# Decoder layer with top-2 experts: proj_b folded away, 14/14 routing groups, ranks ahead of the residual, counts by tile

## The diff under test

1. `proj_b` is no longer added to `x` on VectorE. It is added to v's bias (the probabilities sum to one), and the first layer norm's variance is corrected: minus the variance of `proj_b` as the statistics of `x` and the covariance go in, by four one-column matmuls per quad and one VectorE instruction per round.
2. The groups are 14 and 14 tiles, in 15 and 15 pieces instead of 16 and 14. The border lies within quad 3.
3. The rank matmuls and `pick`, `row_all`, `ridx` come ahead of the attention's residual and the statistics, instead of behind them. A scatter waits for its own tile of `xn`.
4. `qsum` is gone: ranks and counts take one matmul per earlier tile.
5. Group 1's counts and tables are computed in the pipeline's steps 8 and 9, group 0's places one piece earlier, and combinations move in the order of VectorE. The last quad's gathers, combinations and stores go tile by tile.

```diff
-GROUP_QUADS = [range(4), range(4, ROUTED)]
+GROUP_TILES = [range(14), range(14, ROUTED * TQ)]
+GROUP_END = [(ts[-1] // TQ) for ts in GROUP_TILES]
...
 @block.sync
+            for j in range(TQ):
+                t = (ROUTED - 1) * TQ + j
+                sp.wait_ge(last_done, j + 1)
+                sp.dma_start(out[:, t, :], xres[:, t, :]).then_inc(res_out, 16)
...
 @block.gpsimd
-                pool.wait_ge(xn_done, q + 1)
-                pool.wait_ge(ridx_done, q + 1)
                 for t in range(q * TQ, (q + 1) * TQ):
+                    if t % TQ == 0:
+                        pool.wait_ge(ridx_done, q + 1)
+                    pool.wait_ge(xn_done, t + 1)
...
 @block.vector
             def split_value_bias():
+                dve.tensor_tensor(bias_rows[:, :], bv_rows, projb_t, ALU.add).then_inc(bias_rows_done, 1)
...
             def norm_aggr(i):
+                if lo == 0:
+                    last.then_inc(aggr_done, 1)
+                    dve.wait_ge(aggr_done, i + 1)
+                    dve.wait_ge(cov_ps, i + 1)
+                    last = dve.scalar_tensor_tensor(mv[:, 0, :, 1], mv[:, 0, :, 1], projb_mv[:, 1:2], co_ps,
+                                                    ALU.subtract, ALU.add)
...
-            add_proj_bias(0)
+            dve.bn_stats(projb_stats[:, :], projb_t).then_inc(projb_step, 1)
+            dve.bn_aggr(projb_mv[:, :], projb_stats[:, :]).then_inc(projb_step, 1)
+            dve.tensor_scalar(projb_cov[:, :], projb_c, projb_mv[:, 0:1], 2.0 / D, ALU.subtract, ALU.mult)
...
             for i, p, b, d, a in steps():
                 ... (nmr)
+                if d is not None and d < ROUTED:
+                    dve.wait_ge(rank_ps, d + 1)
+                    ... (pick, row_all, ridx)
                 ... (rinv, xres: the residual)
-                if a is not None:
-                    add_proj_bias(a)
-                    last = norm_stats(a, 0)          (this stood ahead of the residual)
-                ... (rank_ps wait, pick)
+                if d == GROUP_END[0]:
+                    counts(0)
+                if d == GROUP_END[1]:
+                    counts(1)
+                if a is not None:
+                    last = norm_stats(a, 0)
                 norm_stats(b, 1)
-                ... (row_all, ridx, qsum)
+                if d == GROUP_END[1]:
+                    chunk_ends(1)
+                    chunk_tables(1)
             dve_copy(6)
-            counts(1)
+            table_to_sbuf(1)
             dve_copy(8)
-            chunk_ends(1)
             gates(0, tiles(ROUTED))
             dve_copy(10)
-            chunk_tables(1)
-            dve_copy(12)
-            table_to_sbuf(1)
+            row_shifts(0)
             gate_sums(0, tiles(ROUTED))
             expert_weights_last()
-            dve_copy(14)
-            row_shifts(0)
+            dve_copy(12)
             row_shift_sums(0)
             chunk_places(0)
+            dve_copy(14)
...
 @block.tensor
+            def covariances(q):
+                pe.wait_ge(x1T_done, q + 1)
+                wait(pe, mv_done, q)
+                for j in range(TQ):
+                    t = q * TQ + j
+                    last = pe.matmul(co_ps[:, j:j + 1], xT[:, t * P:(t + 1) * P], projb_cov[:, :], start=True, stop=True)
+                last.then_inc(cov_ps, 1)
+            def ranks(d):        # now behind the transposes of prob and ahead of probs @ v
+                pe.matmul(rk_ps, ones_b[0:33, :], region_b[0:33, :]...to_broadcast([33, TQ, E]), start=True, stop=False)
+                for t in range(d * TQ):          # the earlier tiles of the same group
+                    pe.matmul(rk_ps[:, lo:hi, :], fours_b[:, :],
+                              osum[:, t:t + 1, :].to_broadcast([P, hi - lo, E]), start=False, stop=False)
+                pe.wait_ge(osum_done, d + 1)
+                ... (the quad's own tiles as before, within a group)
-                    for q in range(GROUP_QUADS[group_of(d)][0], d):
-                        pe.matmul(rk_ps, fours_b[:, :], qsum[:, q:q + 1, :].to_broadcast([P, TQ, E]), ...)
```

More of the change, by code:

```diff
@@ L121, in decoder_layer @@
         r_T = prep[:, D + 1 + S:D + 1 + S + E]
+        bias_rows = sb("bias_rows", [P, D])
+        projb_stats = sb("projb_stats", [P, 6])
+        projb_mv = sb("projb_mv", [P, 2])
+        projb_cov = sb("projb_cov", [P, 1])
         bv_high = sb("bv_high", [P, D], bf16)
@@ L281, in decoder_layer @@
         half_done, res_done = sem("half_done"), sem("res_done")
+        last_half_done, last_done = sem("last_half_done"), sem("last_done")
+        yg_last = [[sem(f"yg_last{j}_{k}") for k in range(TOPK)] for j in range(TQ)]
         xn_last_ps, xn_last_done, w_two_done, w_last_done = (
@@ L317, in where, with group_of_tile @@
                 return g, m - PAIRS[g], 0
[L318 to L321 removed]
+            return g, m // 2, m % 2
+        def group_of_tile(t):
+            return 0 if t in GROUP_TILES[0] else 1
         def loads_of(n):
@@ L347, in wait_copied @@
         def wait_copied(eng, n):
[L349 to L352, removed]
+            if by_vector(n):
+                eng.wait_ge(xcT_dve_done, sum(by_vector(m) for m in range(n + 1)))
             else:
-                eng.wait_ge(xcT_act_done, (n - FRONT_PIECES) // 2 + 1)
+                eng.wait_ge(xcT_act_done, sum(not by_vector(m) for m in range(n + 1)))
         def t_bank(n):
@@ L425, in _ @@
                     load(n)
-            for q in [*range(4), NQ - 1, *range(4, ROUTED)]:
+            for q in [*range(4), NQ - 1, *range(4, ROUTED - 1)]:
                 if q < ROUTED:
@@ L477, in _ @@
                                                 xn[:, t, :], None).then_inc(scat[g], 16)
[L478 to L483, removed]
+            for g in range(NGRP):
+                pool.wait_ge(yidx_done, g + 1)
+                for s in range(RING):
+                    pool.wait_ge(y_out[s], stores_of(s, GROUP_PIECES[g][-1] + 1))
+                for q in range(ROUTED - 1):
+                    for k in range(TOPK):
+                        for t in range(q * TQ, (q + 1) * TQ):
+                            if t in GROUP_TILES[g]:
+                                pool.indirect_dma_start(yg[:, t, k, :], None, yrows[g],
+                                                        bass.IndirectOffsetOnAxis(ap=yidx[:, t, k:k + 1], axis=0)
+                                                        ).then_inc(yg_in[q][k], 16)
+            for j in range(TQ):
+                t = (ROUTED - 1) * TQ + j
                 for k in range(TOPK):
[L485 to L488, removed]
+                    pool.indirect_dma_start(yg[:, t, k, :], None, yrows[1],
+                                            bass.IndirectOffsetOnAxis(ap=yidx[:, t, k:k + 1], axis=0)
+                                            ).then_inc(yg_last[j][k], 16)
         @block.scalar
@@ L562, in _ @@
                         t = d * TQ + j
-                        last = act.activation(xn[:, t, :], xres[:, t, :], ACT.Identity,
-                                              bias=nmr[:, j:j + 1], scale=rstd[:, 1, i * TQ + j:i * TQ + j + 1])
-                    last.then_inc(xn_done, 1)
+                        act.activation(xn[:, t, :], xres[:, t, :], ACT.Identity, bias=nmr[:, j:j + 1],
+                                       scale=rstd[:, 1, i * TQ + j:i * TQ + j + 1]).then_inc(xn_done, 1)
+                if i == NQ:
+                    put(0)
+                    put(1)
                 if i == NQ + 1:
@@ L582, in _ @@
                     act.activation(xnT[:, :], pN[:, :], ACT.Copy).then_inc(xnT_done, 1)
+                if b is not None:
+                    act.wait_ge(logit_ps, b + 1)
+                    act.activation(logit[:, tiles(b), :], lg_ps, ACT.Copy).then_inc(logit_done, 1)
                 if p is not None:
@@ L588, in _ @@
                     norm_root(i + 1)
-                if b is not None:
-                    act.wait_ge(logit_ps, b + 1)
-                    act.activation(logit[:, tiles(b), :], lg_ps, ACT.Copy).then_inc(logit_done, 1)
+                if i == NQ:
+                    put(2)
             def scale_dense(e):
@@ L601, in scale_dense @@
                 last.then_inc(dense_scaled, 1)
-            for n in range(5, ALL_PIECES):
+            for n in range(FRONT_PIECES + 1, ALL_PIECES):
+                if n == GROUP_START[1]:
+                    act_copy(n + (n + 1) % 2)
                 if n % 2 == 1 and n + 2 in GROUP_PIECES[where(n)[0]]:
                     act_copy(n + 2)
-                if n == GROUP_START[1]:
-                    act_copy(n + 1)
                 put(n)
-                if n == 7:
+                if n == 6:
                     act.wait_ge(lin_done, 1)
                     act.activation(lexp[:, tiles(ROUTED), :], lexp[:, tiles(ROUTED), :], ACT.Exp).then_inc(lexp_done, 1)
-                if n == 14:
+                if n == 10:
                     act.wait_ge(xn_last_ps, 1)
```

(151 more changed lines are left out.)

67 lines of the change are left out of this document (30 added, 37 removed).

## The computation

```python
def layer(x, ctx):
    # linear attention: every sequence is one block of 64, the context before it is zero,
    # so this branch leaves only its bias
    x = x + proj_b
    q = layernorm(x) @ Wq.T + bq; k = ctx @ Wk.T + bk; v = ctx @ Wv.T + bv
    x = x + softmax(q @ k.T / sqrt(128)) @ v          # per batch, 64 x 64 scores
    xn = layernorm(x)
    logits = xn @ router_w.T                          # 32 experts
    rw = softmax(logits); vals, idx = top_k(rw, 2)
    return x + sum over the two: vals * (xn @ expert_weights[idx])
```

## Where the time went without the edit

| what | us |
|---|---|
| median of 3 runs | 200.09 |
| lowest, highest | 199.47, 203.24 |
| the profiled execution, and its span | 201.01, 199.2 |
| VectorE busy | 146.6 (74%) |
| TensorE busy | 143.8 (72%) |
| GpSimd busy | 114.0 (57%) |
| ScalarE busy | 103.6 (52%) |

### Its profile

How to read it: one execution, slowest core, us unless ns; L and a number is a source line. 1 busy time by engine, 2 the same in 40 slices (tenths; PEclk the granted TensorE clock), 3 DMA queues, 4 the chain that set the end, 5 groups by cost and what they waited for, 6 DMA issues and landing times.

```text
span 199.2 us, 4127 instructions
## 1 busy us (share of the span) xinstructions
PE 143.8 (72%) x1218; PEld 125.5 (63%) x1218; DVE 146.6 (74%) x648; ACT 103.6 (52%) x260; POOL 114.0 (57%) x134
## 2 busy tenths in 40 slices
PE   0796897968778489959899499681897986990000
PEld 0475675656657278859899399581897976990000
DVE  0987999999999958856458669208559999999720
ACT  2376888797878365364766425534244562562000
POOL 7000007777777777777710038777777777787710
PEclk9999999999999957996999969999599996998555
DMA  5699999941111138789778989986543323222520
GB/s 176 175 292 368 378 405 381 393 185 56 53 53 58 54 129 230 238 245 306 250 276 267 309 256 259 348 288 212 161 155 84 81 53 92 56 53 92 163 76 0
DMA packets 25062, 38.37 MB, mean 193 GB/s; under 512 B 3888, under 2 KB 11344, under 8 KB 25040
## 3 DMA queue, kind: packets, MB, share of 16 engines
q1 hardware_dynamic: 16800, 22.55, 34.8%
q0 software_dynamic: 3584, 7.35, 12.4%
q10 hardware_dynamic: 4656, 8.21, 11.2%
HBM read 20.27 MB, written 17.83 MB: 191 GB/s over the span
## 4 chain that ended last, share of the span: by engine, by line
DVE 27%; PE 22%; POOL 16%; issue 10%; SPq 8%; DMA 6%; ACT 6%; POOLq 1%; ACTq 1%; DVEq 0%
POOL yg L486 16%; SPq L419 5%; DVE stats L743 4%; PE pPT L1038 4%; DVE xres L905 3%; DMA xc<-xrows 3%; PE pN L1038 2%; DMA pack_a<-in_pack_a 2%; PE pV L1038 2%; DVE idx L853 2%; PE pO L1076 2%; DVE xres L736 2%; DVE xres L805 2%; DVE mv L750 1%; PE pXQ L995 1%
## 5 line engine op out<-in xcount | busy, mean ns | idle before, releaser
L475 POOL DMA_INDIRECT xrows<-xn,ridx x56 | 54.3, 969 | 41.9 <-DVE ridx L922 26.4
L486 POOL DMA_INDIRECT yg<-yrows,yidx x56 | 55.9, 999 | 33.1 <-issue 16.8
L1038 PE MATMUL pPT<-W_all,xcT 128*128 (+1 forms) x88 | 14.4, 316 | 5.8 <-DVE xcT L814 4.8
L805 DVE SCALAR_TENSOR_TENSOR xres<-yg,gate,xres 128x128 f32<-128x128 f32 x56 | 15.7, 345 | 3.7 <-DMA yg<-yrows,yidx 3.1
L1038 PEld LDWEIGHTS pPT<-W_all,xcT 128*128 128x128 f32 x88 | 13.0, 227 | 6.6 <-DVE xcT L814 5.0
L563 ACT ACTIVATE xn<-xres,nmr,rstd 128x128 f32<-128x128 f32 x32 | 13.2, 482 | 1.9 <-DVE nmr L884 1.5
L743 DVE BATCH_NORM_STATS2 stats<-xres 128x6 f32<-128x128 f32 x64 | 13.9, 279 | 0.3
L526 ACT ACTIVATE yc<-pPT 128x512 f32<-128x512 f32 x11 | 6.5, 593 | 14.1 <-PE pPT L1038 13.7
L794 DVE TENSOR_TENSOR xres<-xres,scaled_y 128x512 f32<-128x512 f32 x16 | 11.1, 693 | 2.3 <-ACT scaled_y L599 1.0
L1076 PE MATMUL pO<-v,probT 128*128 128x129 f32 x48 | 8.2, 310 | 4.8 <-ACT probT L552 4.8
L1038 PE MATMUL pV<-W_all,xcT 128*128 128x128 f32 (+1 forms) x80 | 10.7, 277 | 0.0
(11 more groups left out here) (182 smaller groups left out, 384.5 us busy)
## 6 DMA issues: line engine op xcount, KB each, us to landing
yrows<-yc ACTq DMA_DIRECT2D x30, 256.0 KB, 4.0
xrows<-zeros SPq DMA_DIRECT2D x2, 2048.0 KB, 20.0
xc<-xrows SPq DMA_DIRECT2D x16, 256.0 KB, 3.9
xc<-xrows SPq DMA_DIRECT2D x56, 64.0 KB
out<-xres SPq DMA_DIRECT2D x8, 256.0 KB, 2.1
xrows<-xn,ridx POOLq DMA_INDIRECT x56
yg<-yrows,yidx POOLq DMA_INDIRECT x56, 2.6
ctxT<-in_ctx_T SPq DMA_DIRECT2D x3, 256.0 KB, 3.9
```

Source lines behind the costliest of these rows:

```text
L475: pool.indirect_dma_start(xrows[g], bass.IndirectOffsetOnAxis(ap=ridx[:, t, k:k + 1], axis=0), xn[:, t, :], None).then_inc(scat[g], 16)
L486: pool.indirect_dma_start(yg[:, t, k, :], None, yrows[g], bass.IndirectOffsetOnAxis(ap=yidx[:, t, k:k + 1], axis=0)).then_inc(yg_in[q][k], 16)
L805: last = dve.scalar_tensor_tensor(xres[:, t, :], yg[:, t, k, :], gate[:, t, k:k + 1], xres[:, t, :], ALU.mult, ALU.add)
L1038: last = pe.matmul(y_bank(n)[:, j * D:(j + 1) * D], xcT[n % 4][:, j * P:(j + 1) * P], W_all[:, ds(cols[j], D)], start=True, stop=True)
```

## On the chip

Change in run time: +6.5%.

The changed kernel took 213.89 us (median of 4 runs, 212.11 to 215.90) against 200.82 us before: ratio 1.0645, 95% interval 1.0507 to 1.0783. It is slower by 13 us, where 6 us less were forecast. A ratio leaves disturbed runs out (one of these four), so it can differ a little from the quotient of two medians. The two profiled executions, 212.11 us after the change and 201.01 before it, lie 11.1 us apart.

What follows compares the result with a forecast made beforehand. GpSimd's back-to-back gathers were taken to bound the end, their start hanging on the VectorE-bound front and group 0's pieces. Gathers 4.6 us earlier plus 1.3 us of tail gave 5.9 us, so 194.2 us, range 190.5 to 198.0.

Steps and rivals of the forecast that it cites:

- The end is bound by GpSimd: End of kernel: 56 gathers back to back, one per 1.28 us, number and pace unchanged; their start, plus the tail, decides.
- A step is VectorE's: Front, gapless VectorE, step about 8.6 us: loses 0.61 and 0.27, gains about 0.2 and 0.4; about 3 us net.
- the other terms: Before the gathers: one piece less 1.3 us, table work out about 1, steps 8 and 9 about 1 back; tail 1.3.
- Group 1's table work in steps 8 and 9: Front's steps 8 and 9: the table work taken out of group 0's pieces takes about 1 us back there.
- One piece less and the tables out of group 0's pieces: Group 0's pieces before the gathers: one piece less gives 1.3 us, table work out about 1, about 1 taken back.
- The tail: Kernel's end: one multiply-add instead of four and a store of one tile instead of four, about 1.3 us less.
- The strongest way to the other side: Front: early ranks hold up both engines, over 1 us more per step; gathers at 120, time 202; no chance of its own.

## Review

### Why the prediction was wrong

Forecast were 194.2 us and a gain of 6 us; measured were 213.9 us against 200.8, a ratio of 1.0645.

**The main cause.** The change moved the front's limit from VectorE to TensorE. A step is counted here from one residual (VectorE's addition of a quad's attention to `x`) to the next. Before the change a front step was 8.8 us of VectorE work almost without gaps. After it, a step runs over TensorE and takes 10.3 us (the first one 9.2): covariance matmuls (0.79 us per quad) stand ahead of the logits, half of the value tiles behind them, the rank matmuls ahead of probs @ v, and in this kernel the granted clock falls from 2.4 to 1.2 GHz for about 3 us in each of the three steps from 30 to 61 us, so that the keys take 1.7 us instead of about 1. The first residual comes 2.85 us late, because TensorE makes the first covariances there and VectorE waits for them; the next four steps lose 6.0 us, the two that hold group 0's counts and tables 3.7, the eighth 0.8. The experts' matmuls behind them win 2.1 us back, and the gathers start 11.2 us late, which is all of the difference between the two profiled spans. With proj_b back on VectorE, the value tiles whole and the counts read behind the statistics, the kernel took 201.6 us, a ratio of 1.0026 to the one before.

Point by point:

- *The end is bound by GpSimd: 56 gathers back to back, whose start decides.* Right. The first gather moved by 11.2 us and the span by 11.2 us. (The rows give one gather per 1.30 us, 71.75 us for 55, not 1.28.)
- *A step is VectorE's and loses 0.88 us of work for 0.6 us of new work and waiting, 3 us net over eight steps.* This step failed, and it holds most of the loss. It was also summed wrongly: 0.28 us over eight steps are 2.2 us and not 3, and with the other terms (1.3, 1 and minus 1 us before the gathers, 1.3 in the tail) the forecast would have been 4.8 us of gain and 195.3 us. VectorE did lose work: from 20 to 60 us it was busy 31.8 us instead of 39.0, which is 8.2 us in a step of 10.3 instead of 8.6 in one of 8.8. But TensorE was taken for an engine with room because VectorE had no gaps. It was in fact busy 33.2 of those 40 us, 7.3 us a step, and 37.1 after the change, 9.6 us a step: the covariances, the tile-wise ranks and the slower clock lie in its row of work between one residual and the next. From the first residual to the fifth it is 34.2 us before and 40.2 us after. Even without the rest of the change VectorE's saving bought nothing: with proj_b and the covariances alone changed in the kernel before, VectorE was busy 35.3 us instead of 39.0, the clock stayed at 2.4 GHz, and a step still took 8.83 us, because VectorE now stood 0.5 us in each for probs @ v, at the end of TensorE's row.
- *Nothing was allowed for the clock.* It is worth about 1.1 us per step: in a kernel with the ranks put back, steps with a fall took 10.3 us and steps without one 9.18, and the changed kernel's own first step, without a fall, took 9.18 as well. With wide matmuls added to the changed kernel the clock held at 2.4 GHz from 20 to 70 us and the steps fell to 9.6 us, although TensorE had more to do; the time, 211.7 us, is not clearly apart from the changed kernel's. Neither part alone brings the fall in each step: with the covariances in the kernel before, or with the value tiles whole (and ScalarE's order with them) in the changed one, the clock stayed at its upper level from 20 to 60 us. Nor are they needed for a single fall: there was one in the four steps with proj_b back on VectorE (a step of 9.96 us instead of 9.1), and one in the kernel with all three parts undone (9.70 instead of 9.10). The Trainium skill, page "TensorE: Matmul & The Clock Gate", section "What's actually happening", says that the gate goes by how busy TensorE has lately been. The trace does not bear that out if busy time is meant: from 22 to 34 us the changed kernel's TensorE was busy 10.7 us and its clock then fell, while before the change it was busy 9.8 us and the clock stayed. What exactly tips it is open.
- *Nothing was allowed for the start of the kernel.* It lost 3 us. The variance correction needs a covariance that needs `xT`. VectorE waited 1.2 and 2.5 us for the first two, and TensorE made the first ahead of the first keys, which began at 8.98 us instead of 8.02. The covariance alone, put into the kernel before, moved the first residual from 18.09 to 21.12 us and the time to 204.3 us (ratio 1.0189, 1.0070 to 1.0309), and the eighth residual was just as late, 85.33 instead of 82.31.
- *Group 1's table work in steps 8 and 9 costs about 1 us; group 0's counts and tables are put at no cost.* The second half failed: the two steps from the fifth to the seventh residual, which hold group 0's tables in both kernels, take 24.7 us instead of 21.0. VectorE reads the counts ahead of its statistics and stands 2.35 us for them, because TensorE makes them behind the value tiles and covariances. That one step took 15.1 us. It took 15.6 with the value tiles whole, 14.8 with proj_b back on VectorE, and 15.4 with the wide matmuls added, where the clock was at 2.4 GHz until 71 us; with the first two together and the counts read behind the statistics it took 11.7, against 12.0 for the kernel before's step with the tables. So the early counts are the likely carrier, but they were not moved alone. What group 1's tables cost was not measured apart.
- *One piece less and the tables out of group 0's pieces bring 1.3 us net.* Right as a sum, and more: from the eighth residual to the first gather it is 32.6 us instead of 34.8, a gain of 2.1, with the cost of group 1's tables in it. How it divides was not measured.
- *The tail brings 1.3 us.* Failed. Gathers and tail take 82.1 us in both kernels. The last combination did become shorter, 0.35 us instead of 1.14, but the gather's landing did not (2.6 us, 2.5 before), and from the end of the last combination to the end of the span it is 7.5 us instead of 6.7: the stores of 64 KB land 2.0 us after their issue (median), those of 256 KB took 2.1. Why the end became 0.8 us longer stays open.
- *The strongest way to the other side: ranks ahead of probs @ v lengthen a step by over a microsecond, 202 us.* The direction was named, but with the wrong carrier, and too small: 202 us would still have been within 2% of the time before, and a loss of over 2% was given 0.05. With only the ranks put back the ratio to the kernel before was 1.0427 (1.0284 to 1.0570), not clearly apart from the changed kernel's 1.0645 (1.0507 to 1.0783). With proj_b, value tiles and counts undone and the ranks still early, a step takes 9.1 us instead of 8.8, and VectorE's wait for the ranks is 0.3 us in each: the eighth residual is 2.6 us late there, and the 3.1 us that are won behind it pay for that.

What stays open: how the 6.0 us between the first and the fifth residual divide between order and clock exactly, since each changes the other. By the steps of 9.18 and 10.3 us, an estimate is that the clock has about 1.1 of the 1.5 us by which each of the three later steps is longer than before. Whether the fall comes from the narrow matmuls themselves or from their place in the row was not separated further.

### What to carry to other kernels

An engine without gaps hides how close the next one is: before work is moved from VectorE to TensorE, add up TensorE's row of work between two dependent events and set it against the length of the step, not against its share of the span. A row of tiny matmuls is not free: each covariance pass took about 0.1 us for one column, 0.79 us for the eight of a quad. After such a move look at the granted clock per stretch; if it falls inside a busy stretch, try another order of the same matmuls: here the value tiles whole again, with ScalarE's copies in their old order and all covariances kept, took the time from 213.9 to 207.8 us.

### What the runs showed that was not expected

- The granted clock fell to half inside a stretch in which TensorE was busy without a gap (3.00 of 3.00 us, clock 0.50), and adding 0.65 us of wide matmuls per step kept it at 1.00 from 20 to 70 us, shortened the steps from 10.3 to 9.6 us and made the kernel no slower, 211.7 us against 213.9.
- Eight one-column passes (L1025) take 0.79 us, hardly less than the eight 32-column ones of the logits (L1204), 0.92 to 0.99 us. Each comes with its own weight load of 128 columns, 192 ns as the median. The Trainium skill, page "TensorE: Matmul & The Clock Gate", section "LDWEIGHTS (loading the stationary operand)", says that a weight load's time goes by its columns; no run here varied them for this matmul.
- A store of a quarter of the size lands hardly sooner: 2.0 us for 64 KB, 2.1 us for 256 KB.
